# Opening of an attention kernel: key maxima spread by TensorE and small DMAs, x loaded first, loads on two queues, scales in three groups

**Profile.** How to read it: one execution, slowest core, us unless ns; L and a number is a source line. 1 busy time by engine, 2 the same in 40 slices (tenths; PEclk the granted TensorE clock), 3 DMA queues, 4 the chain that set the end, 5 groups by cost and what they waited for, 6 DMA issues and landing times. The chain is left out here.

```text
span 1117.4 us, 19682 instructions
## 1 busy us (share of the span) xinstructions
PE 859.7 (77%) x6110; PEld 502.6 (45%) x6110; DVE 818.1 (73%) x1506; ACT 647.1 (58%) x1208; POOL 416.6 (37%) x384
## 2 busy tenths in 40 slices
PE   0169888888888998568898859579999997348666
PEld 0034444444444444325555544257666665223233
DVE  4667676777667778747788765746888888859986
ACT  3126666667667666456666436566555556368680
POOL 3535545645555641024445430052333431000056
PEclk9999898999899999879999989869898988669976
DMA  9225333233233330000000020000000000000013
GB/s 309 67 67 152 77 87 72 75 84 74 66 85 81 77 90 4 1 1 1 1 0 1 1 80 8 5 1 1 1 2 1 0 1 1 0 1 1 0 38 113
DMA packets 109573, 48.14 MB, mean 43 GB/s; under 512 B 73272, under 2 KB 104632, under 8 KB 109512
## 3 DMA queue, kind: packets, MB, share of 16 engines
q1 hardware_dynamic: 43464, 43.19, 12.3%
q10 hardware_dynamic: 66048, 4.20, 3.7%
HBM read 34.26 MB, written 12.58 MB: 42 GB/s over the span
## 5 line engine op out<-in xcount | busy, mean ns | idle before, releaser
L566 ACT ACTIVATE probs<-ps_exp,tile_scale 128x512 f32<-128x512 f32 x320 | 212.1, 684 | 131.3 <-PE ps_exp L627 126.7
L374 DVE TENSOR_REDUCE rowmax<-ps_max 128x2 f32<-128x256 f32 (+3 forms) x256 | 200.1, 807 | 33.4 <-PE ps_max L611 33.0
L609 PE MATMUL ps_max<-ks,qs 96*128 96x384 f16 (+3 forms) x512 | 140.6, 331 | 100.7 <-DVE rowmax L374 54.6
L626 PE MATMUL ps_exp<-qs,ks 98*128 98x384 f16 (+3 forms) x512 | 142.5, 324 | 2.9 <-ACT probs L566 2.6
L609 PEld LDWEIGHTS ps_max<-ks,qs 96*128 96x128 f16 x512 | 52.8, 105 | 140.7 <-DVE rowmax L374 70.7
L1074 POOL TENSOR_TENSOR square<-relu 128x512 f32<-128x512 f32 x64 | 77.4, 1212 | 96.8 <-ACT relu L1042 92.4
L611 PE MATMUL ps_max<-mask_qk,ident 128*128 128x128 bf16 x512 | 109.7, 236 | 0.0
L1594 ACT ACTIVATE gate_sb<-c_g,a_t 128x128 f32<-128x128 f32 x256 | 73.0, 368 | 62.0 <-PE c_g L1788 55.3
L627 PE MATMUL ps_exp<-mask_kq,ident 128*128 128x128 bf16 x512 | 102.9, 233 | 0.0
L640 PE MATMUL ps_out<-probs,vs 128*32 128x512 f32 (+3 forms) x1024 | 93.1, 459 | 3.2 <-ACT probs L566 1.7
L626 PEld LDWEIGHTS ps_exp<-qs,ks 98*128 98x128 f16 x512 | 53.1, 104 | 91.0 <-issue 38.9
(11 more groups left out here) (341 smaller groups left out, 1961.7 us busy)
## 6 DMA issues: line engine op xcount, KB each, us to landing
scratch<-parts SPq DMA_DIRECT2D x32, 256.0 KB, 2.0
qs<-scratch SPq DMA_DIRECT2D x64, 128.0 KB, 2.5
c_sb<-in_ctx SPq DMA_DIRECT2D x8, 512.0 KB, 8.8
x_sb<-in_x SPq DMA_DIRECT2D x8, 512.0 KB, 8.8
vs<-in_ctx ACTq DMA_DIRECT2D x32, 128.0 KB, 3.0
ks<-scratch SPq DMA_DIRECT2D x32, 128.0 KB, 2.7
ks<-scratch SPq DMA_DIRECT2D x64, 64.0 KB, 2.5
out<-x_sb SPq DMA_DIRECT2D x8, 512.0 KB, 2.9
```

Source lines behind the costliest of these rows:

```text
L374: nc.vector.tensor_reduce(rowmax[:, t.slot2, :].rearrange("p (g i) -> p g i", i=QB)[:, 2 * h:2 * h + 2, i], ps_max[n % 2][:, :, 0:P * (i + ...
L566: nc.scalar.activation(probs[:, prob_slot(t, e), :], ps_exp[e % 2][:], ACT.Exp, scale=tile_scale[:, t.slot:t.slot + 1]).then_inc(exp_done, 1)
L609: nc.tensor.matmul(o, qs[0:MAX_AT, t.slot, g, P * i:P * (i + 1)], ks[0:MAX_AT, t.slot, g, 0:P * (i + 1)], start=True, stop=False)
L626: nc.tensor.matmul(o, ks[:, t.slot, g, P * j:P * (j + 1)], qs[:, t.slot, g, P * j:POS], start=True, stop=False)
```

**Starting point.**

| | before |
|---|---|
| median of 3 runs | 1119.36 us (1117.79 to 1122.53) |
| profiled execution, its own time | 1119.15 us |
| its span in the trace | 1117.4 us |
| PE busy | 859.7 us (77%) |
| VectorE (DVE) busy | 818.1 us (73%) |
| ScalarE (ACT) busy | 647.1 us (58%) |
| GpSimd (POOL) busy | 416.6 us (37%) |

**Reference program.**

```python
def _layernorm(x, axis=-1, eps=1e-05):
    m = jnp.mean(x, axis=axis, keepdims=True)
    v = jnp.var(x, axis=axis, keepdims=True)
    return (x - m) / jnp.sqrt(v + eps)
...
def _L0_xattn_ref(q, k, v):            # N_HEADS = D_HEAD = 16
    b, s, d_model = q.shape
    qh = q.reshape(b, N_HEADS, s, D_HEAD)
    kh = k.reshape(b, N_HEADS, s, D_HEAD)
    vh = v.reshape(b, N_HEADS, s, D_HEAD)
    qh = _apply_rope(qh, cos, sin)
    kh = _apply_rope(kh, cos, sin)
    scale = 1.0 / math.sqrt(D_HEAD)
    scores = jnp.einsum('bhqd,bhkd->bhqk', qh, kh) * scale
    scores = jnp.where(causal[None, None], scores, jnp.finfo(scores.dtype).min)
    attn = jax.nn.softmax(scores, axis=-1)
    out = jnp.einsum('bhqk,bhkd->bhqd', attn, vh)
    return out.reshape(b, s, d_model)
...
x = x + _L0_xattn_ref(_layernorm(x, axis=-1), ctx_1024, ctx_1024)
x = x + _L0_ffn_ref(_layernorm(x, axis=-1), ...)
```

**Patch.** The largest key of batch 0 is no longer spread by GpSimd: TensorE transposes the column of 128 partition maxima to a row, VectorE reduces it and copies the result to 128 elements, and TensorE transposes that back to a column. For batches 1 to 3 and 4 to 7 SyncE writes the partition maxima to DRAM and reads them back onto every partition, where VectorE reduces them. The scales of batches 1 to 3 are made in steps -3 and -2, those of batches 4 to 7 in step 3. `x` of a batch is loaded and looked at ahead of its context. SyncE loads batches 0 to 3, ScalarE's queue batches 4 to 7 at the ends of steps -5 and -4. `look` of batch 4 stays at the end of step -3; of batches 5 and 6 it goes to step 0, of batch 7 to step 1. The memsets of `ks` and `qs` go to the end of GpSimd's setup. The weight loads are spread over SyncE's steps 0 to 3. Left out below: the renumbering of the layer-norm turns in the later layers.

```diff
         call = sb("call", [P, B])
+        top_wide = sb("top_wide", [1, P])
         kscale = sb("kscale", [P, B])
...
+        GROUPS = ((1, B // 2), (B // 2, B))
+        tops_dram = [nc.dram_tensor(f"tops{i}", [P, hi - lo], F32, kind="Internal").ap() for i, (lo, hi) in enumerate(GROUPS)]
...
         cmax_ready = m.sem("cmax_ready")
-        cmax_all = m.sem("cmax_all")
+        top_turned, top_wide_ready = m.sem("top_turned"), m.sem("top_wide_ready")
+        tops_written, tops_loaded = m.sem("tops_written"), m.sem("tops_loaded")
         key_steps = m.sem("key_steps")
...
         weight_steps = {}
+        tops_all = wts.low_part[:].rearrange("p k n -> p (k n)").bitcast(F32)[:, 0:P * (B // 2)].rearrange("p (q b) -> p q b", b=B // 2)
         block = ctx.enter_context(nc.Block())
...
-        LOOK_STEPS = {-5: (1, 2), -4: (3,), -3: (4, 5, 6, 7)}
-        SCALES_STEP = TB - AHEAD
+        LOOK_STEPS = {-5: (1, 2), -4: (3,), -3: (4,), 0: (5, 6), 1: (7,)}
+        NORM_STEPS, NORMED_BY, KEYED_BY = {-3: 0, 3: 1}, {-2: 0, 3: 1}, {-2: 0, 3: 1}
+        TOPS_OUT, TOPS_IN = {-3: 0, 2: 1}, {-2: 0, 3: 1}
+        IDENTITY = 4
         WEIGHTS_AT = 6
...
         def _(sp):
-            sp.dma_start(rope[:], A["rope"]).then_inc(rope_loaded, 16)
-            for b in range(B):
+            for b in range(B // 2):
+                sp.dma_start(x_sb[:, b * TB:(b + 1) * TB, :], x_dram[b]).then_inc(x_loaded[b], 16)
                 sp.dma_start(c_sb[:, b * TB:(b + 1) * TB, :], c_dram[b]).then_inc(c_loaded[b], 16)
-                sp.dma_start(x_sb[:, b * TB:(b + 1) * TB, :], x_dram[b]).then_inc(x_loaded[b], 16)
+                if b == 0:
+                    sp.dma_start(rope[:], A["rope"]).then_inc(rope_loaded, 16)
+                if b == 1:
+                    sp.wait_ge(x_loaded[0], 16)
...
             def step(t):
-                if isinstance(t.it, int) and t.n == 1:
-                    wts.load(sp)
                 ahead, near = t.plus(3), t.plus(1)
...
                                      maxparts[:, near.slot2, w, :]).then_inc(maxrow_loaded[near.slot], 16)
+                if isinstance(t.it, int) and t.n in TOPS_OUT:
+                    i = TOPS_OUT[t.n]
+                    lo, hi = GROUPS[i]
+                    sp.wait_ge(cmax_ready, hi)
+                    sp.dma_start(tops_dram[i], cmax[:, lo:hi]).then_inc(tops_written, 16)
+                if isinstance(t.it, int) and t.n in TOPS_IN:
+                    i = TOPS_IN[t.n]
+                    lo, hi = GROUPS[i]
+                    sp.wait_ge(tops_written, 16 * (i + 1))
+                    if i:
+                        sp.wait_ge(key_steps, KEY_STEPS + KEY_STEPS + 1)
+                    sp.dma_start(tops_all[:, :, 0:hi - lo], same_on(tops_dram[i], P)).then_inc(tops_loaded, 16)
+                if isinstance(t.it, int) and t.n in range(4):
+                    wts.load(sp, t.n)
...
+                dve.wait_ge(x_loaded[b], 16)
+                for t in range(b * TB, (b + 1) * TB):
+                    nc.vector.bn_stats(stats[:, t, :], x_sb[:, t, :]).then_inc(prep, 1)
                 dve.wait_ge(c_loaded[b], 16)
...
                                         apply_absolute_value=True).then_inc(cmax_ready, 1)
-                dve.wait_ge(x_loaded[b], 16)
-                for t in range(b * TB, (b + 1) * TB):
-                    nc.vector.bn_stats(stats[:, t, :], x_sb[:, t, :]).then_inc(prep, 1)
...
-            def key_scales(lo, hi):
+            def key_scales(lo, hi, tops):
                 c = keys
-                c.link(nc.vector.tensor_scalar(call[:, lo:hi], call[:, lo:hi], 1e-12, None, ALU.max))
+                c.link(nc.vector.tensor_scalar(call[:, lo:hi], tops, 1e-12, None, ALU.max))
                 c.mark(nc.vector.tensor_scalar(sscale[:, lo:hi], call[:, lo:hi], AD ** -0.5 / KPEAK, None, ALU.mult))
...
+            dve.wait_ge(top_turned, 1)
+            nc.vector.tensor_reduce(call[0:1, 0:1], ps_misc[0:1, 0:P], AX.X, ALU.max).then_inc(top_wide_ready, 1)
+            dve.wait_ge(top_wide_ready, 1)
+            nc.vector.tensor_copy(top_wide[:], call[0:1, 0:1].broadcast_to([1, P])).then_inc(top_wide_ready, 1)
             layer_norm_scales(nc, dve, m, 1, 0, TB)
-            dve.wait_ge(cmax_all, 1)
-            key_scales(0, 1)
+            dve.wait_ge(top_turned, 2)
+            key_scales(0, 1, ps_misc[:, 0:1])
...
             def step(t):
-                if isinstance(t.it, int) and t.n == SCALES_STEP:
-                    dve.wait_ge(prep, TILES)
-                    layer_norm_scales(nc, dve, m, 2, TB, TILES)
-                    dve.wait_ge(cmax_all, 2)
-                    key_scales(1, B)
                 for n in range(NM + 1):
...
                         maximum(t.plus(2), n)
+                if isinstance(t.it, int) and t.n in NORM_STEPS:
+                    i = NORM_STEPS[t.n]
+                    lo, hi = GROUPS[i]
+                    dve.wait_ge(prep, TB * hi)
+                    layer_norm_scales(nc, dve, m, 2 + i, TB * lo, TB * hi)
+                if isinstance(t.it, int) and t.n in KEYED_BY:
+                    i = KEYED_BY[t.n]
+                    lo, hi = GROUPS[i]
+                    dve.wait_ge(tops_loaded, 16 * (i + 1))
+                    keys.link(nc.vector.tensor_reduce(call[:, lo:hi], tops_all[:, :, 0:hi - lo].rearrange("p q b -> p b q"), AX.X, ALU.max))
+                    key_scales(lo, hi, call[:, lo:hi])
                 if isinstance(t.it, int) and t.n in LOOK_STEPS:
...
-            def largest(lo, hi):
-                pool.wait_ge(cmax_ready, hi)
-                nc.gpsimd.partition_all_reduce(call[:, lo:hi], cmax[:, lo:hi], P, RED.max).then_inc(cmax_all, 1)
...
-            for stack in (ks, qs):
-                link(nc.gpsimd.memset(stack[4 * AD:MAX_AT].bitcast(F32), 0.0))
-            largest(0, 1)
             for one in (ident32, ident16):
...
                                              pattern=[[-1, P]], channel_multiplier=1))
+                if one is ident32:
+                    assert n[0] == IDENTITY
             for mask, sign in ((mask_qk, 1), (mask_kq, -1)):
...
             link(nc.gpsimd.memset(m.gate_bias[:], 0.0))
+            for stack in (ks, qs):
+                link(nc.gpsimd.memset(stack[4 * AD:MAX_AT].bitcast(F32), 0.0))
...
             def step(t):
-                if isinstance(t.it, int) and t.n == SCALES_STEP:
-                    largest(1, B)
                 if POOL_OUT == 0 and t.plus(-1).inside():
...
+            BULK = {-5: (4, 5), -4: (6, 7)}
+            def norm_group(i):
+                lo, hi = GROUPS[i]
+                layer_norm_roots(nc, act, m, 2 + i, TB * lo, TB * hi)
             def step(t):
-                if isinstance(t.it, int) and t.n == SCALES_STEP:
-                    layer_norm_roots(nc, act, m, 2, TB, TILES)
+                if isinstance(t.it, int) and t.n in NORMED_BY and t.n < 0:
+                    norm_group(NORMED_BY[t.n])
+                if isinstance(t.it, int) and t.n == TB - AHEAD:
                     act.wait_ge(ln_steps, 2 * LN_STEPS)
-                    act.wait_ge(key_steps, 2 * KEY_STEPS)
+                    act.wait_ge(key_steps, 2 * KEY_STEPS + 1)
                 for e in range(NE):
...
                         wts.turns.scalar(act, 0, wts.LOW)
+                if isinstance(t.it, int) and t.n in BULK:
+                    for b in BULK[t.n]:
+                        act.dma_start(c_sb[:, b * TB:(b + 1) * TB, :], c_dram[b]).then_inc(c_loaded[b], 16)
+                        act.dma_start(x_sb[:, b * TB:(b + 1) * TB, :], x_dram[b]).then_inc(x_loaded[b], 16)
+                if isinstance(t.it, int) and t.n in NORMED_BY and t.n >= 0:
+                    norm_group(NORMED_BY[t.n])
+                if isinstance(t.it, int) and t.n == max(KEYED_BY):
+                    act.wait_ge(ln_steps, 3 * LN_STEPS)
+                    act.wait_ge(key_steps, 3 * KEY_STEPS + 2)
...
             wts.turns.scalar(act, wts.LOW, wts.LOW + 4)
-            layer_norm_roots(nc, act, m, 3)
+            layer_norm_roots(nc, act, m, 4)
             wts.turns.scalar(act, wts.LOW + 4)
...
         def _(pe):
+            pe.wait_ge(consts, IDENTITY)
+            pe.wait_ge(cmax_ready, 1)
+            nc.tensor.transpose(ps_misc[0:1, 0:P], cmax[:, 0:1], ident32[:]).then_inc(top_turned, 1)
+            pe.wait_ge(top_wide_ready, 2)
+            nc.tensor.transpose(ps_misc[:, 0:1], top_wide[:], ident32[0:1, 0:1]).then_inc(top_turned, 1)
             pe.wait_ge(consts, CONSTS)
...
-    def load(self, sp):
+    def load(self, sp, part):
         A, m, loaded = self.A, self.m, self.loaded
-        sp.dma_start(self.fc_raw[:], A["L0_ffn_w_fc"].rearrange("(b p) d -> p b d", p=P)).then_inc(loaded["fc"], 16)
-        sp.dma_start(self.pj_raw[:], A["L0_ffn_w_proj"].rearrange("(b p) d -> p b d", p=P)).then_inc(loaded["pj"], 16)
-        sp.dma_start(self.u_raw[:], A["L0_ffn_u"].rearrange("(b p) r -> p b r", p=P)).then_inc(loaded["u"], 16)
```

(32 more changed lines are left out.)

**Outcome.** Run time went up by 1.2%.

| | before | changed |
|---|---|---|
| median | 1118.57 us (1115.11 to 1122.53, 4 runs) | 1135.78 us (1132.25 to 1139.9, 4 runs) |
| profiled execution, its own time | 1119.15 us | 1132.25 us |
| its span in the trace | 1117.4 us | 1130.5 us |

The ratio of changed to before is 1.0124, with a 95% interval of 1.0076 to 1.0172 (the two medians alone would give 1.015): the change made the kernel slower by more than one per cent. 1110 us, in a range of 1100 to 1118, had been forecast.

The account below looks back on a forecast made before the run. TensorE, busy 86.39 of 100 us, limits the unchanged attention, so only the pipeline's filling gains: 16 us from VectorE's earlier start, less 3 for looks and 4 for the third group, 9 us. Forecast 1110 us, range 1100 to 1118.

Parts of the forecast that it names:

- the first scales: In the opening: batch 0's scales, which ended at 18.08 us, freed about 4 us earlier by the TensorE round trip.
- the first rotation: In the opening: expected at 15 to 23 us, say 20, against 29.99, with half the bulk loads behind.
- The read back: Batches 1 to 3, before the attention: 16,384 packets of 12 bytes, 12 us to landing; VectorE waits, goes on near 50 us.
- 10 ns each: Cost of one packet, taken from queue q10's busy share; about 10 us for 16,384 packets on 16 engines.
- the three looks put into steps 0 and 1: Early attention steps: 8 us of VectorE work against slack of some 3.6 us in a tile; about 3 us lost.
- the third group of scales: Step 3: a stop of ScalarE with two table loads of 1.28 us and VectorE's chain; about 4 us lost.
- gain of 16 us: Filling of the pipeline: VectorE goes on near 50 us instead of 66, the read landing near 49.
- the later tiles pass unchanged: Running attention: TensorE limits it and its tiles do not change, so no gain or loss was entered there.
- the strongest way to the other side: Small packets to 128 partitions cost three times as much, 20 us more; VectorE at 70 us, 1130 us; slower: chance 0.06.

**Why the prediction was wrong.**

**The main cause.** The changed kernel is slower because the read of the largest keys of batches 1 to 3 back onto 128 partitions, written in 12-byte pieces with gaps, took 28.8 us, and VectorE idled 22.93 us for it. With the same read written without gaps, and nothing else altered, it landed in 3.8 us, VectorE did not wait, and the kernel took 1113.45 us and not 1135.78 us: 22.3 us less. Its ratio to the kernel before was 0.9925 (0.9902 to 0.9948) and not 1.0124, so it was faster than before.

**The opening: right for the scales, partly by luck for the rotation.** The prediction had the first scales 4 us earlier and the first rotation at 15 to 23 us, later than its input because it took the bulk loads for what holds GpSimd up. Measured: the first use of the scales started at 13.53 us against 18.08, and the rotation at 14.71 against 29.99, just ahead of the range. The bulk loads did not hold it up: GpSimd waited 2.34 us for its input and for nothing else, while the loads kept the 16 DMA engines full (a share of 1.07 from 10 to 15 us and of 1.02 from 15 to 20; this share can come out a little above 1). What the 9.06 us of idle time in the kernel before were is open; the last section has what speaks for the all-reduce.

**The read back: the step that failed.** The prediction saw the 16,384 pieces and that VectorE would wait for them, took 10 ns each from the share of a queue's packets, spread them over 16 engines, and came to 12 us. It was 28.8 us. The 10 ns were right as busy time: in the stretch from 38 to 70 us, 17,165 packets took 0.362 x 16 x 32 us, 10.8 ns each, some 780 of them larger ones of other transfers; from 50 to 58 us, where all 4,806 packets were of 12 bytes, the share was 32.7%, 8.7 ns each. But that is no elapsed time. The engines were busy for a third of the stretch and idle for the rest. The sum had assumed that a queue of small packets keeps its engines full, and no row had shown that. The Trainium skill, "DMA: Bandwidth & Descriptors", section "Measured (HBM→SBUF, 128 partitions, SWDGE, issued from GpSimd)", gives about 10.5 ns for a packet of a load issued from GpSimd; this trace has 8.7 ns of busy time for a 12-byte packet, which is near it, and the landing at 28.8 us shows that such a figure bounds the transfer only from below.

**What the cost goes by.** Not by pieces or bytes: with half the pieces (8,192, 96 KB) it still took 28.4 us. By partitions: with the strided write on 64 partitions, all 128 pieces in each, it took 16.1 us, though it too had half the pieces and bytes. Less some 2 us to start and end (an estimate: a gap-free transfer of 256 KB in this kernel lands in 2.0 us), that is 26.8 and 14.1 us, or about 3.4 and 3.5 us a partition if each of 16 engines serves 8 or 4 of them in turn. The trace has only the mean of the 16 engines, but this mean shows the turns: in the changed kernel it falls to 0.10 to 0.14 at about 50.4, 53.6, 56.8, 60.4 and 63.6 us, 3.3 us apart, and with half the pieces it swings with the same period. That each turn is one partition of each engine is inferred from this and the two landing times. The same page, section "Why a DMA increments its semaphore by 16 and not by 1", says that a transfer is spread over the largest number of engines up to 16 that divides the slowest dimension of both ends. The trace agrees: that would be 8 partitions for each engine and 4 in the transfer to 64 partitions, and eight turns of 3.3 us are 26.4 of the 28.8 us. With the gaps in the source as well it took 21.8 us, and the turns were 2.4 us long, about eight of them, in which the share went up to 1.1 and down to 0.13. Why 64 and 128 pieces in a partition take the same time, and what the engines wait for within a turn, was not settled.

**What stood behind it on the queue: not in the sum.** Tile 2's transfer to DRAM, next on SyncE's queue, took 25.28 us to issue and landed 0.6 us after the read, so TensorE had no further tile either. It seems to have cost nothing of its own: VectorE waited just as long for the read, and with the gap-free read, where nothing was held up, the step to tile 2 took 16.0 us and not 15.4. No run held up that transfer alone. The page "DMA: Bandwidth & Descriptors" of the Trainium skill, section "Queues, rings and completion order", says that an engine consumes a queue's descriptors in ring order. This trace agrees: while the read ran, from 46 to 66 us, no more than 13 GB/s moved, and the 256 KB of tile 2 only came behind it, at 84 to 180 GB/s from 66.2 to 68.2 us.

**What the looks and the third group give back: right in kind, too small in size.** The prediction took 3 us for the three looks put into steps 0 and 1, and 4 us for the third group of scales, that of batches 4 to 7, in step 3. With the gap-free read in both kernels, tiles 0 to 5 took 70.9 us with the third group and its late looks, and 61.6 us with batches 1 to 7 in one group ahead of step -1, as before the change. From tile 1 to tile 2, where two looks lie, it was 16.0 against 12.4 us, so 3.6 us; from tile 2 to tile 3, with the third look, 12.5 against 12.4 us, so nothing; from tile 4 to tile 5, where ScalarE loads two tables and waits for VectorE's chain, 17.8 against 11.7 us, so 6.1 us and not 4. VectorE's slack, 29 of 100 us on the average, seems to have taken up the single look but not the two that ran one behind the other for 4.9 us, nor the chain. Taking the third group out made the kernel 9.3 us faster by the medians (1104.12 against 1113.45 us), although tile 0 then came 3.9 us later.

**The sum again, with measured terms.** The prediction's gain of 16 us rested on a read of 12 us. With the gap-free read of 3.8 us alone, the first row maxima were copied at 46.31 us against 66.79 before, a gain of 20.5 us; a read of 12 us would have left some 14 of it, an estimate from the two start times. The changed kernel lost the 20.5 and 2.9 us more to the read, and 7.9 us more between tiles 0 and 5, which makes 10.8 us; the last tile stood at 11.3, and the profiled executions differed by 13.1 us. One term stood at nothing in the sum and was not nothing: the prediction let the later tiles pass unchanged. With the gap-free read the kernel was 20.5 us ahead of the kernel before at tile 0, 13.1 at tile 5 and 7.4 at tile 31; with the third group undone as well it was 16.6, 18.5 and 14.4 us ahead. From 300 to 460 us the granted clock was 0.91 and 0.89 in these two and 0.95 before; whether that is the cause was not tried. In the changed kernel itself this term was small (10.8 to 11.3 us behind). The case that the prediction named as the strongest way to the other side, small packets at three times the cost, VectorE going on at 70 us and 1130 us in all, is close to what came: VectorE was released at 68.10 us. The price of the read fits, its reason does not: the 12-byte packets kept the engines busy for 8.7 ns each, no longer than the 10 ns of the forecast. Its chance of 0.06 was too low for a transfer of a shape that no row of the trace had.

**What to carry to other kernels.**

Before a transfer is put on a path where an engine waits for it, make its pieces long at both ends: giving the buffer the width of the data and not of the largest group cut this one from 28.8 to 3.8 us. A packet's share of busy time is a lower bound and not the time of a transfer; where no row has a transfer of the same shape, the range must hold its being several times slower. Work moved out of the opening into the running pipeline is not free because an engine has average slack: a block with a table load and a chain between two engines cost 6.1 us where it stood.

**What the runs showed of the hardware that was not expected.**

A strided write of 12-byte pieces took the same time for 64 pieces in each of 128 partitions (28.4 us) as for 128 pieces (28.8 us), and 16.1 us for 128 pieces in each of 64 partitions. The mean share of the 16 engines rose and fell every 3.3 us while it ran, and every 2.4 us when the source had gaps too (21.8 us).

GpSimd idled twice in the kernel before ahead of the first ordinary operation that followed a `partition_all_reduce` (the first time with its setup between them): 9.06 us before the first rotation and, long after the bulk loads had ended, 6.96 us, of which 4.1 us came after ScalarE had its operand ready (its copy, of 0.63 us, began at 68.15):

```profile
65.52 0.40 POOL L451 PARTITION_ALL_REDUCE call<-cmax  x1 [6.24 <-issue]
72.88 1.14 POOL L488 TENSOR_TENSOR parts<-heads_t,parts 128x512 f16<-128x512 f32 x1 [6.96 <-issue]
```

In the changed kernel, with neither `partition_all_reduce`, the wait ahead of the first rotation was 2.34 us, in the middle of the bulk loads. This and the second of the two idle times suggest that the first belonged to the all-reduce, and not to the bulk loads as the prediction had it. No run put back one of the two alone, so this stays open.
